# The second attention of a transformer block as one pipeline of 32 heads, its second scores with keys on the partitions

## The diff under test

The two sequences' heads become one run of 32 heads in eight groups of four ("quads", one for each key head of each sequence), in 37 steps (`SMALL_HEADS + AGO`) which are written out. Both sequences are projected first; the bias is a matmul of its own (`ones` x `b_bias`). Rotating and splitting is done quad by quad, two quads ahead, by POOL (`by_cos`, `by_sin`, `rotated`, `rest`, `third`) and ACT (`part`); DVE does it for the first quad only. PE turns a quad's rows in three units of four or eight tiles (`turn_unit`), and DVE copies them out (`turned_out`).

A head is now scored twice. In step s PE makes head s's scores with queries on the partitions (`query_scores`, banks 0 to 2), of which DVE takes the row maxima (`maxima`). At the end of a quad DVE splits the 16 maxima into three bf16 parts (`split`), PE turns them (`turn_maxima`), and ACT copies them (`bmxT`). Five steps later (`AGO`) PE makes the same head's scores with keys on the partitions (`key_scores`, banks 4 to 6) and adds the negative maxima by a matmul with `b_pick`. ACT's exponentials of these (`exponentials`) are the turned probabilities already (`bP`, six slots); POOL sets the part above the diagonal to zero (`masked`). The values get a column of ones, so that the values' matmul (`values`) gives the sums too; the division is done after it, on the turned result (`heads_turned`, `normed`). So a head's ten transposes, its three copies and its division of the probabilities are gone.

In a step PE makes all query scores first and then all key scores, then turns maxima (step 0 of a quad) or a unit (steps 1 to 3), and multiplies values in step 1. `bP` lies in the storage of `w_down`, which SP loads a second time after the last values; PE waits for that load before the second mixture's experts. The output projection of the first sequence stands in steps 29 to 33.

The core of the diff ("..." marks what is left out; of the lines removed, which are those of the section above, none is shown):

```diff
+QK = BKV * BG
+BCOLS = QK + BKV * BD
 SPLITS = 8
+QUADS = B * BKV
+AGO = 5
+RING = 6
+SMALL_SCALE = BD ** -0.5
...
+        bqkv = sb("b_qkv_rows", [P, B, BKV * (BREP + 1), ST, BD], F32, low)
+        bv = sb("b_v", [P, NT, BKV, 32], F32, low)
...
+        stack = sb("b_stack", [P, 2, BREP + 1, ST, SPLITS, BD], BF16, low)
+        bqkT = sb("b_qkT", [P, 3, BREP + 1, S], BF16, low)
...
+        at_wd = wd[:].rearrange("p e d -> p (e d)")
+        bP = at_wd[:, 0:RING * WIDE].rearrange("p (r c) -> p r c", r=RING)
+        bmxT = at_wd[:, RING * WIDE:RING * WIDE + S].bitcast(BF16).rearrange("p (a s) -> p a s", a=2)
...
+            sp.wait_ge(b_pv, QUADS)
+            sp.dma_start(wd[:], t["w_down"]).then_inc(ld_dn, 16)
             experts(1)
             for n in range(0, NT, 2):
...
+                def by_cos(Q):
...
+                def by_sin(Q, rows):
+                    turned = lambda v: v.rearrange("p h n (u d) -> p (h n) u d", u=2)
+                    pool.tensor_tensor(bt2[:, Q % 2].rearrange("p (h u d) -> p h u d", u=2, d=BD // 2), turned(rows)[:, :, ::-1],
+                                       turned(bsin[:]), ALU.mult).then_inc(b_t2, 1)
...
+                def rotated(Q):
+                    pool.wait_ge(b_t1, Q + 1)
+                    pool.wait_ge(b_t2, Q)
+                    pool.tensor_tensor(bt1[:, Q % 2], bt1[:, Q % 2], bt2[:, Q % 2], ALU.add).then_inc(b_rot, 1)
...
+                def rest(Q):
+                    pool.wait_ge(b_rot, Q)
+                    pool.wait_ge(b_c1, 2 * (Q + 1))
+                    p1 = stack[:, Q % 2].rearrange("p h n c d -> p (h n) c d")[:, :, 0]
+                    pool.tensor_tensor(heads20(bt2[:, Q % 2]), heads20(bt1[:, Q % 2]), p1, ALU.subtract).then_inc(b_r1, 1)
...
+                def third(Q):
...
+                    r1 = heads20(bt2[:, Q % 2])
+                    q, k = parts_of(Q % 2)
+                    pool.tensor_tensor(q[:, :, 6:8], r1[:, 0:NQ].unsqueeze(2).broadcast_to([P, NQ, 2, BD]),
+                                       q[:, :, 3:4].broadcast_to([P, NQ, 2, BD]), ALU.subtract).then_inc(b_p3, 1)
+                    pool.tensor_tensor(k[:, :, 2::3], r1[:, NQ:].unsqueeze(2).broadcast_to([P, ST, 2, BD]),
+                                       k[:, :, 1:2].broadcast_to([P, ST, 2, BD]), ALU.subtract).then_inc(b_p3, 1)
+                def masked(u):
+                    for c, at in enumerate((0, TURNED_AT[3])):
+                        pool.wait_ge(b_exp, NB * u + 2 + c)
+                        v = bP[:, u % RING, at:at + 2 * S] if c == 0 else bP[:, u % RING, at:at + 2 * P]
+                        v = v.rearrange("p (a s) -> p a s", a=2)[:, :, 0:P]
+                        pool.affine_select(v, v, [[0, 2], [1, P]], ALU.is_ge, 0.0, base=0, channel_multiplier=-1).then_inc(b_mask, 1)
...
+                for s in range(SMALL_HEADS + AGO):
+                    Q, h = s // BREP, s % BREP
+                    if s >= AGO:
+                        masked(s - AGO)
+                    if h == 0 and Q + 1 < QUADS:
+                        third(Q + 1)
+                    if Q + 2 < QUADS:
+                        if h == 0:
+                            by_sin(Q + 2, by_cos(Q + 2))
+                        if h == 1:
+                            rotated(Q + 2)
+                        if h == 2:
+                            rest(Q + 2)
...
+                def part(Q, c):
...
+                    src = heads20((bt1, bt2)[c][:, Q % 2])
+                    q, k = parts_of(Q % 2)
+                    done = (b_c1, b_c2)[c]
+                    nc.scalar.copy(q[:, :, 3 * c:3 * c + 3], src[:, 0:NQ].unsqueeze(2).broadcast_to([P, NQ, 3, BD])).then_inc(done, 1)
+                    nc.scalar.copy(k[:, :, c::3], src[:, NQ:].unsqueeze(2).broadcast_to([P, ST, 3, BD])).then_inc(done, 1)
...
+                rows_out(0)
+                rows_out(1)
+                part(0, 0)
+                xnT_copies(2, (2, 3))
+                part(0, 1)
+                values_out(0)
+                values_out(1)
+                rows_out(2)
+                rows_out(3)
+                part(1, 0)
+                values_out(2)
+                values_out(3)
+                part(1, 1)
...
+                def exponentials(u):
+                    if u >= RING:
+                        act.wait_ge(b_pv, (u - RING) // BREP + 1)
+                    for bank, (a, w) in enumerate(((0, S), (S, S), (2 * S, 2 * P))):
+                        act.wait_ge(b_ks, NB * u + bank + 1)
+                        nc.scalar.activation(bP[:, u % RING, a:a + w], wide[:, a:a + w], ACT.Exp, scale=SMALL_SCALE).then_inc(b_exp, 1)
...
+                def heads_out(Q):
...
+                    nc.scalar.copy(bo[:, Q % 2], ps[:, 3, :]).then_inc(b_ov, 1)
...
+                for s in range(SMALL_HEADS + AGO):
+                    Q, h = s // BREP, s % BREP
+                    if s >= AGO:
+                        exponentials(s - AGO)
+                    if h == 0 and Q >= 1 and Q <= QUADS:
+                        act.wait_ge(b_mt, Q)
+                        if Q >= 3:
+                            act.wait_ge(b_ks, NB * BREP * (Q - 2))
+                        nc.scalar.copy(bmxT[:, (Q - 1) % 2], ps[:, 7, 0:S // 2].bitcast(BF16)).then_inc(b_mxT, 1)
+                    if h == 2 and Q >= 2:
+                        heads_out(Q - 2)
+                    if h >= 2 and Q + 2 < QUADS:
+                        part(Q + 2, h - 2)
...
+                def maxima(s):
...
+                    for bank, tiles in enumerate(IN_BANK):
+                        dve.wait_ge(b_s, NB * s + bank + 1)
+                        for i4 in tiles:
+                            at = SCORE_AT[i4]
+                            op = dve.tensor_reduce(bneg[:, Q % 2, i4, h:h + 1], small[:, at:at + (i4 + 1) * P], AX, ALU.max, negate=True)
+                        op.then_inc(b_max, 1)
...
+                def split(Q):
...
+                    dve.tensor_copy(z[0], m).then_inc(b_split, 1)
...
+                def turned_out(Q, unit, bank):
+                    dve.wait_ge(b_turn, 3 * Q + unit + 1)
...
+                    a, b = ((BREP, BREP + 1), (0, 2), (2, 4))[unit]
+                    dve.tensor_copy(bqkT[:, Q % 3, a:b].rearrange("p h s -> p (h s)"),
+                                    ps[:, bank, :].bitcast(BF16)[:, 0:(b - a) * S]).then_inc(b_qkT, 1)
...
+                def normed(Q):
...
+                    dve.reciprocal(brinv[:], rows[:, :, BD]).then_inc(b_rinv, 1)
...
+                for s in range(SMALL_HEADS + AGO):
+                    Q, h = s // BREP, s % BREP
+                    if s < SMALL_HEADS:
+                        maxima(s)
+                    if h == 3 and Q < QUADS:
+                        split(Q)
+                    if h >= 1 and Q + 1 < QUADS:
+                        turned_out(Q + 1, h - 1, 7)
+                    if h == 0 and Q >= 3:
+                        normed(Q - 3)
+                    if s in OUT_STEPS[KT:]:
+                        add_small(0, OUT_STEPS.index(s) - KT, 7)
...
+                def turn_unit(Q, unit, bank):
...
+                    for c, h in enumerate(((BREP,), (0, 1), (2, 3))[unit]):
+                        for n in range(ST):
+                            mm = pe.transpose(to[:, (c * ST + n) * P:(c * ST + n + 1) * P],
+                                              stack[:, Q % 2, h, n].rearrange("p c d -> p (c d)"), identb[:])
+                    mm.then_inc(b_turn, 1)
...
                 project_small(0)
                 turn_xn(2, 1)
                 pe.wait_ge(xnT_ready, 3 * NT // 2)
...
+                project_small(1)
+                pe.wait_ge(b_qkv, 2)
...
+                for unit in range(3):
+                    turn_unit(0, unit, unit)
...
+                def query_scores(s, bank):
+                    Q, h = s // BREP, s % BREP
+                    if bank == 0 and h in (0, 2):
+                        pe.wait_ge(b_qkT, 3 * Q + 2 + h // 2)
...
+                    if s >= 1:
+                        pe.wait_ge(b_max, NB * (s - 1) + bank + 1)
+                    for i4 in IN_BANK[bank]:
+                        at = SCORE_AT[i4]
+                        pe.matmul(small[:, at:at + (i4 + 1) * P], bqkT[:, Q % 3, h, i4 * P:(i4 + 1) * P],
+                                  bqkT[:, Q % 3, BREP, 0:(i4 + 1) * P], start=True, stop=False)
+                        mm = pe.matmul(small[:, at + i4 * P:at + (i4 + 1) * P], identb[:], maskb[:], start=False, stop=True)
+                    mm.then_inc(b_s, 1)
...
+                def key_scores(u, bank):
+                    U, h = u // BREP, u % BREP
+                    if bank == 0 and h == 0:
+                        pe.wait_ge(b_mxT, U + 1)
+                    if u >= 1:
+                        pe.wait_ge(b_exp, NB * (u - 1) + bank + 1)
...
+                    for j in ((0,), (1, 3), (2,))[bank]:
+                        to = wide[:, TURNED_AT[j]:TURNED_AT[j] + S - j * P]
```

(48 more changed lines are left out.)

508 lines of the change are left out of this document (230 added, 278 removed).

## The program it belongs to

```python
B, T, HID = (2, 256, 256)      # run here with T = 512
H, HKV = (16, 4)
D = HID // H                    # 16
...
q = (x @ Wq + bq).reshape(b, t, H, D)
k = (x @ Wk + bk).reshape(b, t, HKV, D)
v = (x @ Wv + bv).reshape(b, t, HKV, D)
q = q * cos + rotate_half(q) * sin
k = k * cos + rotate_half(k) * sin
...
attn = jnp.einsum('bikgd,bjkd->bkgij', qg, k) * scale
attn = jnp.where(causal, attn, jnp.finfo(dt).min)
p = jax.nn.softmax(attn.astype(jnp.float32), axis=-1).astype(dt)
out = jnp.einsum('bkgij,bjkd->bikgd', p, v).reshape(b, t, H * D)
return out @ Wo
```

## Baseline

| what | value |
|---|---|
| median of 3 runs | 957.2 us (955.63 to 957.79) |
| span of the profiled execution | 956.4 us |
| what lies around the span, against the median | 0.8 us |
| PE busy | 747.8 us (78%) |
| DVE busy | 630.1 us (66%) |
| ACT busy | 385.3 us (40%) |
| POOL busy | 262.3 us (27%) |

### Profiler output for the unedited kernel

One profiled execution on the slowest core, in us unless ns is written; L12 is line 12 of the kernel. 1 busy time (PEld: TensorE's weight loads), 2 busy tenths in 40 slices (PEclk: granted clock), 3 DMA queues, 4 the chain that ended last, 5 costly groups with the idle time before them and its releaser, 6 DMA issues. The chain is left out here.

```text
span 956.4 us, 13709 instructions
## 1 busy us (share of the span) xinstructions
PE 747.8 (78%) x4362; PEld 476.1 (50%) x4378; DVE 630.1 (66%) x1764; ACT 385.3 (40%) x1112; POOL 262.3 (27%) x271
## 2 busy tenths in 40 slices
PE   4689999999999998999877964366685666876970
PEld 2346555555665555778633542344454443633540
DVE  5768878888888785221595556677746784595643
ACT  1344545555455554210213200577715785222300
POOL 2523333333333330000236175200020000145175
PEclk9789999999999999999797985679985898996995
DMA  6000000000000000009703232000000000103343
GB/s 258 0 1 34 1 4 19 33 0 22 0 0 0 22 1 1 1 11 411 274 1 108 82 99 66 1 1 1 1 0 1 1 1 1 45 1 91 95 119 94
DMA packets 18387, 45.42 MB, mean 47 GB/s; under 512 B 4000, under 2 KB 12832, under 8 KB 17952
## 3 DMA queue, kind: packets, MB, share of 16 engines
q1 hardware_dynamic: 13440, 31.26, 8.9%
q0 software_dynamic: 4896, 13.51, 4.9%
HBM read 36.96 MB, written 7.34 MB: 46 GB/s over the span
## 5 line engine op out<-in xcount | busy, mean ns | idle before, releaser
L1123 PE MATMUL ps<-w_qkv_a,xnT 128*128 (+2 forms) x256 | 99.2, 516 | 11.2 <-ACT nq L556 10.5
L820 DVE TENSOR_REDUCE negmax<-ps 128x1 f32<-128x512 f32 (+3 forms) x128 | 57.0, 486 | 67.0 <-PE ps L1161 67.0
L591 ACT COPY pT<-ps 128x512 f32<-128x512 f32 (+1 forms) x96 | 43.2, 523 | 125.6 <-PE ps L1241 125.6
L1158 PE MATMUL ps<-kT,qT 128*128 128x512 f32 (+3 forms) x256 | 87.5, 464 | 1.0 <-DVE qT L789 1.0
L556 ACT ACTIVATE nq<-ps,hnm,hrs 128x128 f32<-128x128 f32 x160 | 59.4, 460 | 65.6 <-POOL hnm L467 65.6
L465 POOL TENSOR_TENSOR hrs<-hve,half 128x5 f32<-128x5 f32 x32 | 38.6, 1206 | 159.5 <-DVE hneg L804 159.4
L525 POOL DMA_INDIRECT xg<-y_rows,slot_of x64 | 64.8, 1012 | 57.6 <-DMA y_rows<-turn 37.7
L1173 PE MATMUL ps<-pT,vA 128*128 128x512 f32 (+3 forms) x256 | 75.9, 440 | 0.0
L870 DVE TENSOR_REDUCE negmax<-ps 128x1 f32<-128x512 f32 (+3 forms) x128 | 54.5, 482 | 31.5 <-PE ps L1295 31.5
L609 ACT ACTIVATE b_p<-ps,negmax 128x512 f32<-128x512 f32 (+3 forms) x128 | 67.0, 529 | 17.9 <-DVE negmax L870 17.4
L459 POOL TENSOR_TENSOR ma<-nq,rotA 128x512 f32<-128x512 f32 x32 | 54.0, 1687 | 65.5 <-ACT nq L556 65.5
(11 more groups left out here) (161 smaller groups left out, 1577.2 us busy)
## 6 DMA issues: line engine op xcount, KB each, us to landing
w_down<-in_w_down SPq DMA_DIRECT2D x1, 4096.0 KB, 14.9
y_rows<-turn SPq DMA_DIRECT2D x32, 128.0 KB
w_qkv_a<-in_w_qkv SPq DMA_DIRECT2D x4, 768.0 KB, 5.6
w_gate<-in_w_gate SPq DMA_DIRECT2D x4, 512.0 KB, 3.4
w_o<-in_w_o SPq DMA_DIRECT2D x1, 2048.0 KB, 12.6
xn_rows<-xn SPq DMA_DIRECT2D x2, 1024.0 KB, 10.2
x_res<-in_x SPq DMA_DIRECT2D x2, 512.0 KB, 6.1
xg<-y_rows,slot_of POOLq DMA_INDIRECT x64, 2.8
```

The costliest lines, as they stand in the source:

```text
L820: op = dve.tensor_reduce(negmax[:, kp, i4:i4 + 1], wide[:, at:at + (i4 + 1) * P], AX, ALU.max, negate=True)
L1123: mm = pe.matmul(dst, xnT[:, k, col:col + P], w, start=(k == 0), stop=(k == KT - 1))
L1158: pe.matmul(wide[:, at:at + (i4 + 1) * P], qT[:, st, h, i4 * P:(i4 + 1) * P], kT[:, st, 0:(i4 + 1) * P], start=True, stop=False)
```

## On the chip

Change in run time: -9.2%.

The change takes the kernel from 957.5 to 871.4 us (ratio 0.9083, 95% interval 0.9044 to 0.9123). The forecast was 893, range 866 to 930. The profiled execution has a span of 870.2 us against 956.4.

What follows compares the result with a forecast made beforehand. Waits, not a full engine, bound the kernel; afterwards a ring through ACT and POOL would. Quads save 46 us, between sequences 31, beginning 6; projection costs 3, trailing steps 11, tail 5: 64 less, 893 us, range 866 to 930.

Steps and rivals of the forecast that it cites:

- the ring forecast: Steady quads: a ring of waits through ACT, POOL and PE sets 15.1 us a quad, against 20.2 before.
- the forecast's own: Range of the main forecast, 883 to 906 us: masks 0.3 to 0.9 us, handoffs 0.05 to 0.2; chance 0.50.
- Seven equal quads: After a first quad of 10 us, seven quads at 15.1 us each, 105.7 us, plus 3 for the first sequence's projection.
- First ring alone: Rival: POOL quicker than priced, so only DVE's ring counts, 13.4 us a quad; 881, down to some 870; chance 0.17.
- the second ring: Query and key scores, ACT's exponentials and parts, POOL's masks and third parts, PE's unit and values: 15.1 us a quad.
- A swinging clock: Rival: PE spends half the time at 1.2 GHz, 18 us a quad on average, +20 us, 913; chance 0.14.
- Dear masks: Rival: a `masked` selection costs 1.69 us, POOL becomes the bound at 19.3 us a quad; 925; chance 0.10.
- no overlap: Rival: the steps don't overlap, 37 steps at 4.95 us, 183 us; 946; chance 0.03.
- 1.2 GHz throughout: Rival: PE stays at 1.2 GHz through the pipeline, 25.4 us a quad, +95 us, 988, slower than before; chance 0.06.
- `project_small` in the way of the first scores: Beginning: PE projects the second sequence (603 to 610.5) before turning quad 0; first scores at 613 against 619.2.
- The last steps: Five trailing steps of the pipeline, bound by PE, 11 us, ending at 742.7.
- the tail: Chain from the last exponentials to the last statistics, 14.7 us against 10.0 before, ending at 757.4.

Runs made afterwards that it cites:

- masks_twice: The changed kernel with each of POOL's mask selections made twice, the second changing nothing; 877.56 us.
- third_parts: The changed kernel with third_first's edit, ACT's part copies a step earlier, and POOL's remainder ahead of the masks of step 2; 868.40 us.
- quad0_parts: quad0_first with ACT's copies of the late tiles behind the third quad's parts of the same step instead of ahead of them; 872.06 us.
- quad0_first: The changed kernel with the second sequence's last three tiles projected behind the query scores of steps 0 to 2; 869.91 us.
- third_first: The changed kernel with POOL writing the third parts ahead of the masks in step 0 of a quad; 871.41 us.
- bank_by_bank: The changed kernel with each bank's key scores right behind its query scores, instead of all query scores first; 871.87 us.

## Looking back

### Why the prediction was right

**The sign and the path.** A stage of waits became one with a full PE, and the ring forecast is the one that the chain shows and that masks_twice lengthens. Four marks (first scores, unit waiting for third parts, DVE idle before step 2's maxima, clock 1.00 from the second quad) came as written; DVE's idle there was 2.24 us. Two did not: the values' groups stand 12.70 us apart and not about 15, and the last statistics came at 735.3 and not near 757.

**The number.** 871.4 lies in the wide range, 866 to 930, but not in the forecast's own, 883 to 906. The wide range had been drawn around the rivals. Half of the miss is something that no rival spoke of ("Seven equal quads" below), so that the range holds it is in part luck.

**The size of the ring.** 15.1 us a quad was forecast, 12.70 came. By the chain from 653.23 to 665.92, against the prediction's terms: query and first key scores 1.41 (1.3); ACT 6.19 (6.9), since its instructions start before the one ahead ends (`heads_out` at 655.87, the exponentials ahead of it end at 656.00) and the first mask starts before the last exponentials end (660.83 against 661.04); masks 0.73 with their gaps (1.3); third parts 1.56 (1.8); unit and values 2.68 (2.7); the named handoffs 0.13 (1.1), the others being already within the starts of the rows. Handoffs were the most over-priced, then ACT, whose overlap no row of before was read for, and the masks. By the Trainium skill's page ("GPSIMD Engine Reference", 4.1 Engine selection) the prediction had an estimate of 0.2 us for a selection. The trace's 407 ns lies about halfway between that and the 650 taken. That 12.70 is also the prediction's sum for PE alone is chance: PE's own work is the 12.1 of third_parts.

**Seven equal quads.** This step failed. The five middle quads took 63.3 us (634.91 to 698.2) against 75.5: 12.2 less, by the ring. But the second quad took 9.6, since no values and no closed ring exist yet, and the last with its projection 11.7 instead of 18.1, since no unit and no third parts are left to make: 11.9 us less for these two. Half of the miss is a pipeline's filling and emptying priced at the steady rate.

**Rivals.** First ring alone: its condition (POOL quicker than priced) holds, its time (870 to 881) is the measured one, but its mechanism is not what sets the kernel; with the second ring out of the way a quad takes 12.1 us by PE's own work, and a ring through DVE shows only at 11.6, not 13.4. The copies of units were priced by a float row, 1.27 us, and took 684 ns. The Trainium skill ("VectorE: DVE Perf Modes", Why PSUM operands drop a tier) says that a PSUM operand still allows the two-per-cycle mode for 16-bit data and only one per cycle for fp32. The 0.67 ns a column of these copies beside the 1.24 of the earlier trace rows, an addition in fp32, agree. A swinging clock: 1.00 in all of the stage's lines from the first scores on, so the 20 us priced for it did not come. A small form of it did in other traces: in seven of the twelve below the first row of the table the second quad had a clock of 0.84 to 0.86 and took 10.6 to 11.3 us, in the others 1.00 and 9.5 to 10.2. Dear masks, no overlap, 1.2 GHz throughout: none came.

**The rest.** `project_small` in the way of the first scores: right to 0.4 us, and of little worth (quad0_parts). The last steps took 1.3 us more (PE waited 1.33 for ACT's copy of the maxima, and the prediction's terms there add up to 11.5, not 11), the tail 1.7 less. The second `w_down` was issued at 726.0 and landed at 738.1, 47 us ahead of the first expert: free, as costed.

### What to carry to other kernels

Write a pipeline's rings down link by link, price each from its nearest row, and then price the first and last rounds apart from the steady one, since rings that aren't closed yet cost nothing. When PE stands still for 5% of a loop, three limits can lie within 10%: shorten them together, since each edit alone only hands the time to the next limit. And read small gains from the stage in the trace, not from the total, as long as what follows can start at either clock.

### What the hardware showed beside this

**DVE beside POOL.** Sixteen-column operations on DVE took 0.17 us with POOL idle and 0.35 to 1.18 us while POOL ran its products and differences. The Trainium skill ("GPSIMD Engine Reference", 8. Key points) says that GpSimd shares its SBUF interfaces with VectorE. The trace agrees, and shows that the tiny operation waits for POOL's to end: the four of quad0_first ended at 621.02, 621.40, 622.22 and 623.05, each 0.03 us behind one of POOL's (620.99, 621.37, 622.19, 623.02). So the price, up to sevenfold here, is what is left of POOL's operation.

**The clock behind an idle tail.** The same router matmuls took 3.8 us in four of the thirteen traces of the changed kernel and its variants and 7.09 us in five, 2.4 and 1.2 GHz, in the others between:

```profile
738.19 3.79 PE L1525 MATMUL ps<-w_router,xnT 128*128 128x64 f32 x32 [0.68 <-ACT xnT L610]
```

```profile
738.10 7.09 PE L1524 MATMUL ps<-w_router,xnT 128*128 128x64 f32 x32 [0.68 <-ACT xnT L610]
```

These are third_first and bank_by_bank, with the same chain of short waits ahead of them. What follows the stage took 131.8 to 135.6 us with the former and 135.8 to 138.2 with the latter; that spread, with the second quad's clock, is what hid edits worth 2 to 4 us. What decides which level the chip grants there, no run here shows.
